# A transformer block on one core: the last output group of a unit moved to the end of the next unit's first step, and the lead reordered

**Profile.** How to read it: one execution, slowest core, us unless ns; L and a number is a source line. 1 busy time by engine, 2 the same in 40 slices (tenths; PEclk the granted TensorE clock), 3 DMA queues, 4 the chain that set the end, 5 groups by cost and what they waited for, 6 DMA issues and landing times.

```text
span 825.5 us, 17415 instructions
## 1 busy us (share of the span) xinstructions
PE 814.7 (99%) x7024; PEld 345.9 (42%) x7024; DVE 720.9 (87%) x888; ACT 630.5 (76%) x1156; POOL 104.1 (13%) x198
## 2 busy tenths in 40 slices
PE   7999999999999999999999999999999999999998
PEld 5665553333333333333333333333333333344666
DVE  4667789999999999999999999999999999955453
ACT  2342338998988898989988998999899888987231
POOL 4765420000000110000001100000011000003100
PEclk9999999999999999999999999999999999999999
DMA  5226231212212220202031302021312110001111
GB/s 155 71 68 215 93 136 56 52 43 52 46 37 56 69 72 25 66 16 67 15 81 44 82 15 67 19 63 32 79 50 73 43 40 15 16 28 44 41 39 39
DMA packets 29037, 47.95 MB, mean 58 GB/s; under 512 B 9613, under 2 KB 15757, under 8 KB 26909
## 3 DMA queue, kind: packets, MB, share of 16 engines
q1 hardware_dynamic: 28956, 46.84, 20.3%
HBM read 24.77 MB, written 21.76 MB: 56 GB/s over the span
## 4 chain that ended last, share of the span: by engine, by line
PE 92%; ACT 5%; DVE 1%; POOL 1%; DMA 1%; issue 0%; SPq 0%; DVEq 0%; POOLq 0%
PE ps_a L955 35%; PE ps_o L984 34%; PE ps_o L852 5%; PE ps_a L839 3%; PE ps_a L843 2%; PE ps_b L839 2%; ACT probs L586 2%; PE ps_b L843 2%; ACT o_sb L573 2%; PE ps_b L971 2%; PE ps_a L872 1%; PE ps_m L835 1%; PE ps_m L971 1%; PE ps_a L1051 1%; PE ps_o L877 1%; DMA wi<-wd_t 1%
## 5 line engine op out<-in xcount | busy, mean ns | idle before, releaser
L672 DVE TENSOR_REDUCE nmax<-ps_a 128x1 f32<-128x1024 f32 x512 | 612.1, 1220 | 17.0 <-PE ps_a L955 15.5
L586 ACT ACTIVATE probs<-ps_b 128x512 f32<-128x512 f32 x672 | 382.2, 598 | 41.2 <-PE ps_b L971 7.6
L955 PE MATMUL ps_a<-k_stack,q_stack 33*128 33x512 f32 x1024 | 364.7, 441 | 0.2 <-DVE hid L648 0.2
L984 PE MATMUL ps_o<-probs,v_all 128*9 128x256 f32 x4096 | 309.4, 381 | 0.6 <-ACT probs L586 0.6
L971 PE MATMUL ps_b<-q_stack,k_stack 35*128 35x512 f32 x672 | 270.4, 444 | 1.5
L955 PEld LDWEIGHTS ps_a<-k_stack,q_stack 33*128 33x128 f32 x1024 | 152.5, 184 | 211.4 <-DVE nmax L672 183.4
L586 ACT ACTIVATE probs<-ps_m 128x512 f32<-128x512 f32 x336 | 200.9, 598 | 19.5 <-PE ps_m L971 2.0
L971 PE MATMUL ps_m<-q_stack,k_stack 35*128 35x512 f32 x336 | 149.4, 445 | 0.8
L984 PEld LDWEIGHTS ps_o<-probs,v_all 128*9 128x9 f32 x4096 | 64.9, 88 | 179.0 <-ACT probs L586 90.6
L971 PEld LDWEIGHTS ps_b<-q_stack,k_stack 35*128 35x128 f32 x672 | 111.5, 184 | 11.1 <-ACT probs L586 10.2
L506 POOL CAST m_halves<-nmax 128x16 fp32r<-128x16 f32 x32 | 6.3, 198 | 528.1 <-DVE nmax L672 528.0
(11 more groups left out here) (76 smaller groups left out, 411.2 us busy)
## 6 DMA issues: line engine op xcount, KB each, us to landing
q_stack<-q_halves_scratch SPq DMA_DIRECT2D x64, 128.0 KB
k_stack<-k_halves_scratch SPq DMA_DIRECT2D x64, 128.0 KB
outputs_scratch<-o_sb SPq DMA_DIRECT2D x32, 256.0 KB, 2.1
k_halves_scratch<-parts SPq DMA_DIRECT2D x9, 512.0 KB, 3.8
q_halves_scratch<-parts SPq DMA_DIRECT2D x14, 256.0 KB, 2.5
gathered<-outputs_scratch SPq DMA_DIRECT2D x8, 256.0 KB, 3.6
gathered<-inverse_sums_scratch SPq DMA_DIRECT2D x8, 256.0 KB, 3.3
out<-x SPq DMA_DIRECT2D x7, 256.0 KB, 2.3
```

The costliest lines, as they stand in the source:

```text
L586: act.activation(probs[:, s % 2, h, :], score_banks[scores[u, s, k][0]], ACT.Exp, scale=SCALE_QK).then_inc(exp_done, 1)
L672: dve.tensor_reduce(nmax[:, half, j, a, t:t + 1], (bank or ps_a[j])[:, :, :], AX.XY, ALU.max, negate=True).then_inc(max_done, 1)
L955: mm = pe.matmul((bank or ps_a[j])[:, kh, :], q_stack[rows, c, half, a, q0:q0 + P], k_stack[rows, c, a, kh * 512:(kh + 1) * 512], start=Tr ...
L984: mm = pe.matmul(ps_o[VW * h:VW * h + DH + 1, cols], v_all[:, g // BG * KT + s, g % BG * GH + h, :], probs[:, s % 2, h, cols], start=(s == ...
```

**Starting point.**

| | us |
|---|---|
| time, median of 3 (range) | 827.16 (826.92 to 827.41) |
| time of the profiled execution | 827.3 |
| its span | 825.5 |
| TensorE busy | 814.7 (99%) |
| VectorE busy | 720.9 (87%) |
| ScalarE busy | 630.5 (76%) |
| GpSimd busy | 104.1 (13%) |

**Computes.**

```python
# x (4, 1024, 128) f32; HEADS 16, HEAD_DIM 8, HIDDEN 384
x = x + 0.5 * ffn(layernorm(x))     # ffn: (silu(h @ wg.T) * (h @ wu.T)) @ wd.T
x = x + attention(layernorm(x))     # q, k, v = h @ qkv_w.T + qkv_b;
                                    # softmax(q @ k.T / sqrt(8)) @ v; @ out_w.T + out_b
x = x + 0.5 * ffn(layernorm(x))
# wg, wu, wd: int32 / 127
```

**Change tried.** The group of products that a unit leaves over runs whole at the end of the next unit's first step, not in its middle, and the copy of its output follows the fourth exponential instead of the second. The reciprocal of the sums is taken one step later. In the lead, ScalarE waits for the ones before its first copy of v; VectorE normalizes three tiles of the first block (before: two) and does so ahead of the casts of the weights; tile 13 of the maxima stands in the middle of the last down projection, and tile 17 takes the place of a fill ahead of the last q and k projection.

```diff
--- before.py
+++ after.py
@@ -32,7 +32,7 @@
 KT = SEQ // P
 STEPS = KT
 LEAD = 3
-INVERT_STEP = 4
+INVERT_STEP = 5
 
 SQ = 32
 
@@ -231,7 +231,7 @@
         rstd_ready = sem("rstd_ready")
         ln1_ready = sem("ln1_ready")
         ln2_ready = sem("ln2_ready")
-        other_half_ready = sem("other_half_ready")
+        others_ready = sem("others_ready")
         xn_ready = sem("xn_ready")
         xT_done = sem("xT_done")
         xT_copied = sem("xT_copied")
@@ -459,7 +459,7 @@
                 rstd_of(1, n, BT * n, BT * (n + 1))
                 if n >= 2:
                     pool.wait_ge(xT_done, T_INDEX[1, n - 2] + 1)
-                norm_block(n, xn, ln1_ready, BT if n > 0 else BT // 2)
+                norm_block(n, xn, ln1_ready, BT if n > 0 else 1)
 
             def second_norm(n):
                 rstd_of(2, n, BT * n, BT * (n + 1))
@@ -542,11 +542,12 @@
 
             def copy_v(n):
                 act.wait_ge(v_done, n + 1)
+                if n == 0:
+                    act.wait_ge(ones_set, 1)
                 act.copy(v_all[:, BT * n:BT * (n + 1), :, 0:DH],
                          ps_o[:, :].rearrange("p (t h e) -> p t h e", t=BT, h=HEADS)).then_inc(v_copied, 1)
 
             copy_xT(1, 0)
-            act.wait_ge(ones_set, 1)
             for n in range(NBLK):
                 silu_chunk(n, 0, pairs[gate_pair(n, 0)][0])
                 if n >= 2:
@@ -585,7 +586,7 @@
                             act.wait_ge(pv_done, g - 1)
                         act.activation(probs[:, s % 2, h, :], score_banks[scores[u, s, k][0]], ACT.Exp,
                                        scale=SCALE_QK).then_inc(exp_done, 1)
-                        if u > 0 and (s, k) == ((0, 3) if u == LAST else (0, 1)):
+                        if u > 0 and (s, k) == (0, 3):
                             copy_o(u - 1)
 
 
@@ -691,15 +692,15 @@
             dve.wait_ge(x_loaded[0], 16)
             link(block_stats(0))
             variance(0, BT, -1.0)
+            dve.wait_ge(rstd_ready, 1)
+            for j in range(1, BT):
+                ins = dve.tensor_scalar(xn[:, 0, j, :], x[:, j, :], mean[:, j:j + 1], rstd[:, j:j + 1], ALU.add, ALU.mult)
+            ins.then_inc(others_ready, 1)
             dve.wait_ge(ffn_w_loaded, 16 * 3)
             dve.tensor_scalar(w_gate[:, :], wi[:, 0, :], SCALE_INT8, None, ALU.mult)
             dve.tensor_scalar(w_up[:, :], wi[:, 1, :], SCALE_INT8, None, ALU.mult)
             dve.tensor_scalar(w_down[:, :, :].rearrange("p c d -> p (c d)"), wi[:, 2, :], SCALE_INT8, None,
                               ALU.mult).then_inc(weights_ready, 1)
-            dve.wait_ge(rstd_ready, 1)
-            for j in range(BT // 2, BT):
-                ins = dve.tensor_scalar(xn[:, 0, j, :], x[:, j, :], mean[:, j:j + 1], rstd[:, j:j + 1], ALU.add, ALU.mult)
-            ins.then_inc(other_half_ready, 1)
             dve.wait_ge(x_loaded[1], 16)
             link(block_stats(1))
             variance(BT, KT, -1.0)
@@ -728,9 +729,10 @@
                     link(block_stats(n + 2))
                     variance(BT * (n + 2), BT * (n + 3), -1.0)
             lead_max(len(EARLY_MAX))
+            lead_max(len(EARLY_MAX) + 1)
             residual(NBLK - 1, NBLK - 1)
             second_stats(NBLK - 1)
-            for i in range(len(EARLY_MAX) + 1, LEAD_TILES):
+            for i in range(len(EARLY_MAX) + 2, LEAD_TILES):
                 lead_max(i)
                 if i == 2 * STEPS:
                     turn_max(0, 0)
@@ -826,7 +828,7 @@
                 i = T_INDEX[stage, n]
                 pe.wait_ge((ln1_ready, ln2_ready, xn_ready)[stage - 1], n + 1)
                 if i == 0:
-                    pe.wait_ge(other_half_ready, 1)
+                    pe.wait_ge(others_ready, 1)
                 if i > 0:
                     pe.wait_ge(xT_copied, i)
                 if stage == 3 and n < 2:
@@ -843,11 +845,13 @@
                 pe.matmul(banks[1], w_up[:, c * P:(c + 1) * P], xT[:, n % 2, :],
                           start=True, stop=True).then_inc(up_done, 1)
 
-            def down(f, n):
+            def down(f, n, between=None):
                 pe.wait_ge(hid_done, CH * (f + 1))
                 if f > 0:
                     pe.wait_ge(res_done, f)
                 for j in range(BT):
+                    if between is not None and j == BT // 2:
+                        lead_max(between)
                     for c in range(CH):
                         mm = pe.matmul(ps_o[:, j * P:(j + 1) * P], hid[:, n % 2, c, j * P:(j + 1) * P],
                                        w_down[:, c, :], start=(c == 0), stop=(c == CH - 1))
@@ -998,7 +1002,7 @@
                     pv(u, g, c, s - 1, part)
                 elif u == 0:
                     fill(BLK // 2)
-                elif part == 0:
+                elif part == 1:
                     pv_whole(u, s)
 
 
@@ -1017,8 +1021,7 @@
             pe.wait_ge(hid_done, CH * NBLK)
             lead_max(12)
             pe.wait_ge(v_copied, NBLK - 2)
-            down(NBLK - 1, NBLK - 1)
-            lead_max(13)
+            down(NBLK - 1, NBLK - 1, 13)
             transpose_xn(2, NBLK - 2)
             lead_max(14)
             last_qk(NBLK - 2)
@@ -1027,9 +1030,8 @@
             lead_max(16)
             transpose_xn(2, NBLK - 1)
             pe.wait_ge(v_copied, NBLK - 1)
-            fill(BLK)
+            lead_max(17)
             last_qk(NBLK - 1)
-            lead_max(17)
             last_v(NBLK - 1)
             lead_max(18)
             pe.wait_ge(v_copied, NBLK)
```

**After the run.** Change in run time: +0.21%.

| | before | after |
|---|---|---|
| time, median of 19 runs each (range), us | 827.1 (826.78 to 827.66) | 828.33 (827.97 to 830.0) |
| ratio, 95% interval | | 1.0021 (1.0015 to 1.0027) |
| span of the profiled execution, us | 825.5 | 826.2 |
| TensorE busy, us | 814.7 | 811.0 |
| VectorE busy, us | 720.9 | 721.9 |

By its median the kernel became slower by 1.2 us, 0.15%; 822.0 with a range of 817.5 to 825.6 had been forecast. The times of after lie in two heaps: 11 runs from 827.97 to 828.37, median 828.09, at a mean granted clock of 1.00, and 8 from 829.64 to 830.0 at 0.998. The ratio in the table is nearer to that of the means (828.86 and 827.13) than to that of the medians. All 19 runs of before were at 1.00, so like with like the change costs 1.0 us.

The account below looks back on a forecast made before the run. TensorE, busy all through, and VectorE's maxima were taken to hold the pace together in the middle, VectorE at the lead's end. 827.2 - 2.4 (boundaries) - 1.6 (start) - 1.2 (end of lead) = 822.0 us, range 817.5 to 825.6.

Parts of the forecast that it names:

- the boundaries of the units: First two steps of a unit, 5.17 us instead of 4.85: moving group and copy gains 0.08 per boundary, 2.4 in all.
- the start: First silu no longer waits for the ones; third chunk's matmul starts near 13.9 instead of 15.54, 1.6 us less.
- the end of the lead: VectorE sets the time: one 1.2 us reduction moves ahead of the residual, a tile replaces a fill; 1.2 us less.
- The first, ahead of the whole group: Second pair of maxima matmuls waits 0.2 us for its bank, until VectorE ends the third reduction near 301.25 to 301.3.
- The second wait, for the copy: After the whole group, the next group wants the output bank at about 303.7, the copy ends near 303.75: some 0.1.
- The old boundary's 0.32: Loss in a unit's first two steps before the change, 5.17 us instead of 4.85; about 10 us over 30 boundaries.
- the old order's whole loss at a boundary: Of the 0.32 us lost in a unit's first two steps, not all was expected back.
- The way to a slower kernel that the forecast thought the strongest: Copy behind four exponentials delays next group 0.5 us, not 0.1; boundaries cost 0.3 more, lead's gains lost; about 833; slower 0.05.

**Why the prediction was wrong.**

The forecast was 822.0 us: 2.4 less at the boundaries of the units, 1.6 less at the start, 1.2 less at the end of the lead. The kernel takes 828.33, 1.2 us more than before, and 828.09 by its 11 runs at a granted clock of 1.00; the other 8, at a mean of 0.998, took 1.8 us more, and below it is the runs at 1.00 that are compared. The main cause is the move of the whole last group of products and of the copy behind it: it exchanges one wait of TensorE, 0.45 us, for two that together are 0.51. With the move alone, and the old lead, the kernel took 829.32 us against 827.11; with the reordered lead alone it took 825.83 (at a clock of 1.00). Of the 6.1 us between forecast and result, 4.7 are the units (2.4 to be gained, 2.3 lost) and 1.2 the end of the lead; the rest isn't traced.

**The boundaries, forecast as 0.08 gained each, cost 0.06 more each.** This is the step that failed. The two waits that the forecast named are there, but both are longer than it had them.

The first, ahead of the whole group, was put at 0.2 us and measures 0.30. It was laid to VectorE's reductions alone. VectorE does hold back the second pair of maxima matmuls, which comes 0.84 after the first instead of 0.66, and these 0.18 are what the forecast said. What it left out is the score bank: only three banks take scores, and the fourth score matmul of the step, which now runs ahead of the group, writes the bank of the first. The first one's exponential starts 0.54 after its matmul and lasts 0.60. It ends at 320.40, the fourth one's weights are loaded at 320.45, and the group starts 0.43 after that. A kernel with reductions of 1155 instead of 1219 ns has the same 0.30 there, with the same 0.05 and 0.43. The forecast had moved that matmul forward without asking for its bank. That the bank holds it is read from the traces; no run had a fourth bank.

The second wait, for the copy, was put at 0.1 and measures 0.21. TensorE goes on from the whole group at 321.86, the copy runs from 322.00 to 322.59, and the next group starts at 322.73. So the two hand-overs take 0.14 each, where the forecast had 0.16 for both (group's end at 303.0, a copy of 0.59, its end at 303.75), and TensorE has 0.66 of other work to cover the 0.87, not 0.7. With a copy of 64 instead of 512 columns (0.21 us instead of 0.59, most of the attention output left out) that wait vanished and the kernel took 822.05 us in its one run at a clock of 1.00, 6.0 less than the changed kernel's 828.09; the runs at 0.998 differ by as much. That is 30 times 0.21.

The sum itself was loose, too. The old boundary's 0.32 less 0.2 and 0.1 leaves 0.02, not 0.08. And 0.32 wasn't TensorE's old wait: that was 0.45, since one whole group takes 0.98 where two halves take 1.10. Against 0.45, two waits of 0.3 in all would have been a gain of 0.15, and the measured 0.51 is a loss of 0.06.

**Six of the 30 boundaries cost more still.** Around each change of the batch a reciprocal of 0.54 us stands among VectorE's reductions, and there VectorE does hold TensorE: from copy to copy these units take 19.88 us, the others 19.77, and 19.71 before. That is 0.66 us more; with the shorter reductions they take 19.77 as well, and the kernel's runs at a clock of 1.00 took 827.37. The forecast had counted 30 equal boundaries, though the one that it read is one of the six. Ordinary ones cost 1.6 us in all, with the 0.66 the 2.27 that the units lost.

**That the old order's whole loss at a boundary was not to be had back** was right. The way to a slower kernel that the forecast thought the strongest, the copy behind all four exponentials, isn't what happened. In the changed kernel the exponentials don't hold the copy: it starts 0.14 after TensorE goes on from the group. Its 833 us fits its own terms only with the lead's gains kept (827.2 + 9 - 2.8); without them it would have been 836. The copy is held by an exponential when the group is cut into two halves, one in the middle of the step and one at its end: then the first wait is gone, the wait for the copy grows to 0.37, and the kernel took 827.50 at a clock of 1.00, 0.6 less than with the whole group, most of which is won at the six boundaries.

**The start, forecast as 1.6, gave 1.58, in part by luck.** Without the wait for the ones the third chunk is held by the transpose of the second block, as said. But that block is normalized at 13.49, not at 13.08, as VectorE, which now normalizes three tiles of the first block instead of two ahead of it, comes to its statistics 0.42 later (8.60, before 8.18), and the chunk starts at 14.19, not 13.9: 1.35 sooner than before. The other 0.24 come from its first two matmuls, which take 0.86 instead of 1.10. The forecast had neither.

**The end of the lead, forecast as 1.2, gave nothing.** The pair of maxima matmuls in the middle of the down projection put the residual off: of the 1.58 us only 0.71 were left there. The place of the fill gave 0.87 back: at the last pair ahead of the fills the lead is 1.58 us ahead again. The forecast took VectorE for the engine that ends the lead, as its last maximum stood at the end of the chain. But in that stretch the chain alternates between pairs of maxima matmuls (0.66) and fills (0.84) of TensorE, 1.50 a tile, and VectorE's 1.2 fit in between. One reduction less behind the residual is worth nothing there. With the reordered lead alone the kernel gained 1.3 us at a clock of 1.00 (825.83 against 827.11).

So the sum that the runs bear out is 1.3 us gained by the lead and 2.2 lost by the move, 1.0 more in all at a clock of 1.00 (828.09), and a lower clock in 8 of 19 runs on top.

**What to carry to other kernels.**

- Before moving a block of work on a busy engine, list for each instruction that moves forward which buffer it needs and who frees it, all of them: here the wait for VectorE and the wait for a score bank lay 0.12 us apart (by the starts in one trace), and shortening the reductions brought nothing at 24 of 30 boundaries.
- A hand-over there and back (group, copy, next group) costs its two latencies beside the copy, 2 x 0.14 + 0.59 us here; it must be covered by work that the waiting engine has, 0.66 here.
- Where two engines run at nearly the same pace, the engine that the chain names says little of what its speed is worth. The chain laid 55% to VectorE in the changed kernel and 1% with 5% shorter reductions, and that brought 0.5 to 0.7 us of 828; only shortening one of them tells.
- Look at every repetition of a stretch, not at one: 24 boundaries had one limit and six another, where a rare instruction of 0.54 us took VectorE's slack.

**What the hardware showed beside.**

**With the reordered lead TensorE's clock sometimes falls near the lead's end, and that costs 1.5 to 1.8 us.** Every kernel with the reordered lead has runs at a mean granted clock of 0.998: 8 of 19 of the changed kernel (829.64 to 830.0 against 827.97 to 828.37), 3 of 10 with the lead alone (827.32 to 827.58 against 825.75 to 826.07), 5 of 10 with the halves, 5 of 10 with shorter maxima, 3 of 4 with the short copy. None of the 8 runs with the old lead and the move, and none of the 10 of the kernel before with shorter maxima, was at 0.998. One of 23 runs of the kernel before was at 0.994, with 832.72 us; no trace shows it, and it isn't explained. The profiled execution of the lead alone caught the fall. Its windows, of TensorE first:

```profile
112.00:114.00 2.00, 1.69 (x7) 1.09 (x8) 1.67 (x2) 0.59 (x1) 1.84 (x4) 0.94 0.00 0
114.00:116.00 2.00, 2.00 (x3) 0.70 (x3) 1.32 (x2) 0.28 (x1) 0.04 (x1) 0.50 0.05 8
116.00:118.00 2.00, 2.00 (x10) 1.24 (x8) 0.75 (x1) 1.06 (x2) 0.00 (x0) 0.71 0.02 8
```

and its timeline there:

```profile
112.29 0.66 PE L837 MATMUL ps_m<-ident,xn 128*128 128x128 f32 x4 [1.13 <-POOL xn L454]
...
113.62 3.68 PE L876 MATMUL ps_b<-xT,w_qkv 128*128 128x512 f32 x4
```

TensorE was idle for 1.13 us ahead of the last transposes. In the kernel before it was 0.30: TensorE's own work ahead of them now ends 1.6 us sooner, the normalized rows that they need only 0.73, and the fill that stood behind them is gone. After that the granted clock fell to 0.50, the lower of the two levels of 1.2 and 2.4 GHz, and the four projection matmuls took 3.68 us, against 1.98 for the same four in the changed kernel's trace at a clock of 1.00: 1.70 us, and the heaps lie 1.5 to 1.8 apart. That trace of the changed kernel has an idle time of 1.12 at the same place and kept its clock at 1.00. So in the traces the fall came only where this idle time was, but not each time. That the idle time is its cause, or that the fill by itself would have kept the clock up, wasn't tried. The Trainium skill, page "TensorE: Matmul & The Clock Gate", section "What's actually happening", says that a hardware monitor sets the array's clock by how busy the engine has lately been, with the two states 1.2 and 2.4 GHz. The trace agrees with the levels: 0.50 over a whole window of 2 us and 1.00 over others; 0.94 and 0.71 are windows that hold some of both.
